# Nine of eleven chunks of a down product in two f32r parts, with GpSimd making six low weight parts

### What is the reference?

```python
# x: [4, 256, 512] float32; attention and a three-expert layer come first,
# the gated layer below is third, a second three-expert layer comes last
def gated(x, w_gate, w_up, w_down):          # I = 1376, H = 512
    s = silu(einsum('bsh,ih->bsi', x, w_gate))
    _, idx = top_k(-abs(s), I // 2)          # the smaller half of each row ...
    s = s.at[rows, idx].set(0.0)             # ... is set to zero
    s = s * einsum('bsh,ih->bsi', x, w_up)
    return einsum('bsi,hi->bsh', s, w_down)  # the down product

x = x + attention(layernorm(x), ...)
x = x + experts(layernorm(x), ...)
x = x + gated(layernorm(x), ...)
x = x + experts(layernorm(x), ...)
```

### What does the change do?

Chunks 0 to 8 of the down product are split into a high and a low part, where chunks 5 to 7 were; chunks 9 and 10 stay in f32. VectorE copies the turned product with other operations, nine for each row instead of seven. In `down`, the matmuls with the high product come ahead of those with the low product. VectorE makes the high parts of nine chunks of the weight and the low parts of the last three of them; GpSimd makes the low parts of the first six. The new tiles take the place of a part of the DMA scratch, which is set to 1,024 bytes.

```diff
@@ -267,6 +267,11 @@
         pickout = sb("pickout", [P, 1 + LADDER], F32)
 
 
+        NSPLIT, NEARLY = 9, 6
+        wd_hi_first = sb("wd_hi_first", [P, NEARLY, D], F32R)
+        prodT_low_first = sb("prodT_low_first", [P, NEARLY, P], F32R)
+
+
         arena = at[0]
         W = 4 * KC * D * E
         LATE = 2 * W
@@ -343,8 +348,6 @@
         aT_lo = sb("aT_lo", [P, 2, KC, P], F32R)
         assert at[0] <= arena + G_AT
 
-        SPLIT = slice(5, 8)
-        NSPLIT = SPLIT.stop - SPLIT.start
         at[0] = past_hT
         hT_all = sb("hT_all", [P, 2, KC, P], F32, hT_lo_at)
         wg_end_hi = [sb(f"wg_end_hi{c}", [P, IT], F32R) for c in range(2)]
@@ -352,11 +355,9 @@
         mlp_size_main = sb("mlp_size_main", [P, I], F32)
         mlp_prod = sb("mlp_prod", [P, I], F32)
         mlp_flag = sb("mlp_flag", [P, I], BF16)
-        prodT_at = at[0]
-        prodT = sb("prodT", [P, IC, P], F32)
-        prodT_hi = sb("prodT_hi", [P, NSPLIT, P], F32R, prodT_at + 4 * SPLIT.start * P)
-
-        prodT_low = [sb("prodT_low0", [P, NSPLIT - 1, P], F32R)]
+        prodT_hi = sb("prodT_hi", [P, NSPLIT, P], F32R)
+        prodT_end = sb("prodT_end", [P, IC - NSPLIT, P], F32)
+        prodT_low_middle = sb("prodT_low_middle", [P, 2, P], F32R)
         assert at[0] <= arena + G_AT, at[0] - arena - G_AT
 
 
@@ -374,14 +375,14 @@
 
         wg_end_hi += [sb(f"wg_end_hi{2 + n}", [P, IT], F32R, arena + (G_AT, 0)[n] + MAIN + TAIL) for n in range(2)]
         wu_end_hi = sb("wu_end_hi", [P, KC, IT], F32R, b2_at)
-        prodT_low.append(sb("prodT_low1", [P, 1, P], F32R, bias_proj_at))
+        prodT_low_last = sb("prodT_low_last", [P, 1, P], F32R, bias_proj_at)
         wu_hi = sb("wu_hi", wide_shape, F32R, arena + W)
 
         wd_at = arena + LATE + W - 4 * IC * D
         wdT = sb("wdT", [P, IC, D], F32, wd_at)
-        wd_lo = sb("wd_lo", [P, NSPLIT, D], F32R, wd_at + 4 * SPLIT.start * D)
-        wd_hi = sb("wd_hi", [P, NSPLIT, D], F32R, wd_at - 4 * NSPLIT * D)
-        assert SPLIT.start > 4 and SPLIT.stop == 8
+        wd_lo = sb("wd_lo", [P, NSPLIT, D], F32R, wd_at)
+        wd_hi_rest = sb("wd_hi_rest", [P, NSPLIT - NEARLY, D], F32R, wd_at - 4 * (NSPLIT - NEARLY) * D)
+        assert NSPLIT == 9 and NEARLY == 6 and IC == 11
         assert MAIN + TAIL + 4 * IT <= W and 4 * IC * D <= W and TAIL <= 4 * E * D
 
 
@@ -394,7 +395,15 @@
         hT_hi_third = sb("hT_hi_third", [P, KC, P], F32R)
         hT_all_third = sb("hT_all_third", [P, KC, P], F32, at[0])
         hT_lo_third = sb("hT_lo_third", [P, KC, P], F32R)
-        assert at[0] <= wd_at - 4 * NSPLIT * D
+        assert at[0] <= wd_at - 4 * (NSPLIT - NEARLY) * D
+
+        def down_high(c):
+            return wd_hi_first[:, c, :] if c < NEARLY else wd_hi_rest[:, c - NEARLY, :]
+
+        def product_low(c):
+            if c < NEARLY:
+                return prodT_low_first[:, c, :]
+            return prodT_low_middle[:, c - NEARLY, :] if c < NSPLIT - 1 else prodT_low_last[:, 0, :]
 
         def size_rows(n):
             return (mlp_s_main, mlp_size_main) if n % 2 == 1 else (mlp_s_next, mlp_size_next)
@@ -471,7 +480,7 @@
                          hT_low=sig("mlp_hT_low", 1), gate=sig("mlp_gate", 1), up=sig("mlp_up", 2),
                          silu=sig("mlp_silu", 1), size=sig("mlp_size", 1), probe=sig("mlp_probe", 2 + 3 * len(STEPS)),
                          pick=sig("mlp_pick", 7), check=sig("mlp_check", 1), mask=sig("mlp_mask", 2), prod=sig("mlp_prod", 2),
-                         slow=sig("mlp_slow", SLOW), prodT_ps=sig("mlp_prodT_ps", 3), prodT=sig("mlp_prodT", 7),
+                         slow=sig("mlp_slow", SLOW), prodT_ps=sig("mlp_prodT_ps", 3), prodT=sig("mlp_prodT", 9),
                          y_ps=sig("mlp_y_ps", 1), y_add=sig("mlp_y_add", 1))
         gate_in, b2_here = sem("gate_in"), sem("b2_here")
 
@@ -753,6 +762,10 @@
             mlp_low(1)
             mlp_low(2)
             norm_rstd(norm3, T - 1)
+            pool.wait_ge(wd_high, 1)
+            for c in range(NEARLY):
+                nc.gpsimd.tensor_tensor(wd_lo[:, c, :], wdT[:, c, :], wd_hi_first[:, c, :].bitcast(F32),
+                                        ALU.subtract).then_inc(wd_low, 1)
             for n in range(T):
                 if n >= 1:
                     norm_rstd(norm4, n - 1)
@@ -1636,29 +1649,30 @@
                 need(dve, mlp.y_add, n, 1)
                 norm_stats(norm4, n)
 
-            def split_product(n, chunks_ps):
-                nc.vector.tensor_copy(prodT_hi[:, :, :], chunks_ps).then_inc(mlp.prodT.sem, 1)
-                need(dve, mlp.prodT, n, 2)
-                for low, part in zip(prodT_low, (slice(0, NSPLIT - 1), slice(NSPLIT - 1, NSPLIT))):
-                    nc.vector.tensor_tensor(low[:, :, :], chunks_ps[:, part, :], prodT_hi[:, part, :].bitcast(F32),
-                                            ALU.subtract).then_inc(mlp.prodT.sem, 1)
-
             def keep_product(n):
-                for k in range(3):
-                    need(dve, mlp.prodT_ps, n, k + 1)
-                    chunks = min(4, IC - 4 * k)
-                    if k == 2 and I % P:
-                        chunks -= 1
-                    turned_ps = ps[:, PROD_BANK[k], :].rearrange("p (c t) -> p c t", t=P)
-                    if k == 1:
-                        split_product(n, turned_ps[:, SPLIT.start - 4:SPLIT.stop - 4, :])
-                        chunks = SPLIT.start - 4
-                    nc.vector.tensor_copy(prodT[:, 4 * k:4 * k + chunks, :], turned_ps[:, 0:chunks, :]
-                                          ).then_inc(mlp.prodT.sem, 1)
-                    if k == 2:
-                        m = I - I // P * P
-                        nc.vector.tensor_copy(prodT[0:m, IC - 1, :], ps[0:m, PROD_BANK[2], chunks * P:(chunks + 1) * P]
-                                              ).then_inc(mlp.prodT.sem, 1)
+
+                def turned_ps(k):
+                    return ps[:, PROD_BANK[k], :].rearrange("p (c t) -> p c t", t=P)
+
+                def low(dst, chunks_ps, cs, done):
+                    need(dve, mlp.prodT, n, done)
+                    nc.vector.tensor_tensor(dst, chunks_ps, prodT_hi[:, cs, :].bitcast(F32), ALU.subtract
+                                            ).then_inc(mlp.prodT.sem, 1)
+
+                need(dve, mlp.prodT_ps, n, 1)
+                nc.vector.tensor_copy(prodT_hi[:, 0:4, :], turned_ps(0)).then_inc(mlp.prodT.sem, 1)
+                low(prodT_low_first[:, 0:4, :], turned_ps(0), slice(0, 4), 1)
+                need(dve, mlp.prodT_ps, n, 2)
+                nc.vector.tensor_copy(prodT_hi[:, 4:8, :], turned_ps(1)).then_inc(mlp.prodT.sem, 1)
+                low(prodT_low_first[:, 4:6, :], turned_ps(1)[:, 0:2, :], slice(4, 6), 3)
+                low(prodT_low_middle[:, :, :], turned_ps(1)[:, 2:4, :], slice(6, 8), 3)
+                need(dve, mlp.prodT_ps, n, 3)
+                nc.vector.tensor_copy(prodT_hi[:, 8:9, :], turned_ps(2)[:, 0:1, :]).then_inc(mlp.prodT.sem, 1)
+                nc.vector.tensor_copy(prodT_end[:, 0:1, :], turned_ps(2)[:, 1:2, :]).then_inc(mlp.prodT.sem, 1)
+                low(prodT_low_last[:, :, :], turned_ps(2)[:, 0:1, :], slice(8, 9), 6)
+                m = I - I // P * P
+                nc.vector.tensor_copy(prodT_end[0:m, 1, :], ps[0:m, PROD_BANK[2], 2 * P:3 * P]
+                                      ).then_inc(mlp.prodT.sem, 1)
 
             dve.wait_ge(bits_set, BITS + 1 + LADDER)
             dve.wait_ge(wu_here, 32)
@@ -1672,9 +1686,10 @@
             nc.vector.tensor_tensor(wu_end_lo[:, :, :], wu_end_raw[:, :, :], wu_end_hi[:, :, :].bitcast(F32),
                                     ALU.subtract).then_inc(wu_low, 1)
             dve.wait_ge(wd_here, 32)
-            nc.vector.tensor_copy(wd_hi[:, :, :], wdT[:, SPLIT, :]).then_inc(wd_high, 1)
-            dve.wait_ge(wd_high, 1)
-            nc.vector.tensor_tensor(wd_lo[:, :, :], wdT[:, SPLIT, :], wd_hi[:, :, :].bitcast(F32),
+            nc.vector.tensor_copy(wd_hi_first[:, :, :], wdT[:, 0:NEARLY, :]).then_inc(wd_high, 1)
+            nc.vector.tensor_copy(wd_hi_rest[:, :, :], wdT[:, NEARLY:NSPLIT, :]).then_inc(wd_high, 1)
+            dve.wait_ge(wd_high, 2)
+            nc.vector.tensor_tensor(wd_lo[:, NEARLY:, :], wdT[:, NEARLY:NSPLIT, :], wd_hi_rest[:, :, :].bitcast(F32),
                                     ALU.subtract).then_inc(wd_low, 1)
             router = Router(route2, 0, CHECK_BANK, 8)
             search(0)
@@ -2120,32 +2135,47 @@
                     last.then_inc(mlp.prodT_ps.sem, 1)
 
             def down(n):
-                for c in range(4):
-                    if c == 0:
-                        need(pe, mlp.prodT, n, 1)
-                    nc.tensor.matmul(ps[:, Y_BANK, :], prodT[:, c, :], wdT[:, c, :], start=(c == 0), stop=False)
+
+                def high_rows(cs):
+                    for c in cs:
+                        for w in (down_high(c), wd_lo[:, c, :]):
```

(53 more changed lines are left out.)

### What did one profiled run look like?

How to read it: one execution, slowest core, us unless ns; L and a number is a source line. 1 busy time by engine, 2 the same in 40 slices (tenths; PEclk the granted TensorE clock), 3 DMA queues, 4 the chain that set the end, 5 groups by cost and what they waited for, 6 DMA issues and landing times.

```text
span 671.8 us, 10382 instructions
## 1 busy us (share of the span) xinstructions
PE 639.3 (95%) x3872; PEld 493.9 (74%) x3872; DVE 490.0 (73%) x947; ACT 343.6 (51%) x539; POOL 90.9 (14%) x185
## 2 busy tenths in 40 slices
PE   4988999989998999999999899999999999999997
PEld 4866678669666677887778767867767776788776
DVE  6756595697589789986789765484575898987656
ACT  4313635623524765342278997485583926344221
POOL 4411002102100111100124000100100140200000
PEclk9989999999999999999999999999999999999999
DMA  8395513331743413000054000000002306000000
GB/s 283 96 255 192 153 50 93 101 95 51 237 125 115 187 40 130 0 1 1 0 182 157 0 1 1 0 1 0 1 0 67 123 9 227 13 19 17 17 31 32
DMA packets 31908, 52.15 MB, mean 78 GB/s; under 512 B 3449, under 2 KB 17148, under 8 KB 30303
## 3 DMA queue, kind: packets, MB, share of 16 engines
q1 hardware_dynamic: 31282, 49.84, 22.9%
q10 hardware_dynamic: 576, 1.64, 1.1%
HBM read 42.87 MB, written 8.40 MB: 76 GB/s over the span
## 4 chain that ended last, share of the span: by engine, by line
PE 82%; DVE 10%; ACT 4%; DMA 1%; ACTq 1%; issue 1%; POOL 1%; SPq 0%; DVEq 0%
PE ps L2062 15%; PE ps L1931 13%; PE ps L1898 13%; PE ps L1761 5%; PE ps L2126 4%; PE ps L2146 4%; DVE nmax L1117 3%; PE ps L1839 3%; PE ps L2135 3%; PE ps L1777 2%; PE ps L1907 2%; PE ps L1829 2%; PE ps L1741 2%; DVE nmax L1114 2%; PE ps L2118 1%; ACT sign_junk L1003 1%
## 5 line engine op out<-in xcount | busy, mean ns | idle before, releaser
L832 ACT ACTIVATE probsT<-ps 128x1536 f32<-128x1536 f32 x32 | 46.2, 1450 | 30.1 <-PE ps L1829 29.9
L872 ACT ACTIVATE funs<-ps 128x512 f32<-128x512 f32 x16 | 9.5, 595 | 88.3 <-PE ps L1900 78.8
L698 POOL TENSOR_SCALAR ln_spread<-ln_moments 128x1 f32<-128x1 f32 x24 | 8.9, 371 | 270.0 <-DVE ln_moments L1189 269.9
L1195 DVE SCALAR_TENSOR_TENSOR junk<-x_sb,gate_row 128x512 f32<-128x512 f32 x48 | 41.0, 854 | 1.0
L1466 DVE SCALAR_TENSOR_TENSOR x_sb<-b_row,coef,x_sb 128x512 f32<-128x512 f32 x48 | 38.0, 792 | 1.8
L1656 DVE COPY prodT<-ps 128x512 f32<-128x512 f32 (+2 forms) x24 | 10.4, 462 | 39.4 <-PE ps L2118 39.4
L1117 DVE TENSOR_REDUCE nmax<-ps 128x4 f32<-128x1024 f32 x32 | 38.8, 1213 | 0.0
L1003 ACT ACTIVATE sign_junk<-mlp_size_next,minus_guess 128x1376 bf16<-128x1376 f32 x24 | 34.6, 1443 | 0.8
L1003 ACT ACTIVATE sign_junk<-mlp_size_main,minus_guess 128x1376 bf16<-128x1376 f32 x24 | 34.6, 1443 | 0.7
L933 ACT CAST aT_hi<-ps 128x512 fp32r<-128x512 f32 x32 | 17.2, 591 | 34.2 <-PE ps L1907 34.2
L691 POOL TENSOR_TENSOR parts<-resid,parts 128x512 bf16<-128x512 f32 x16 | 18.7, 1172 | 101.3 <-ACT parts L807 101.3
(11 more groups left out here) (314 smaller groups left out, 1807.3 us busy)
## 6 DMA issues: line engine op xcount, KB each, us to landing
cuts<-parts SPq DMA_DIRECT2D x16, 384.0 KB, 2.7
qst<-cuts SPq DMA_DIRECT2D x48, 128.0 KB, 2.6
w_first_raw<-in_L_ffn_w SPq DMA_DIRECT2D x6, 1024.0 KB, 7.7
w_second_raw<-in_L_ffn_w SPq DMA_DIRECT2D x6, 1024.0 KB, 8.5
kst<-cuts SPq DMA_DIRECT2D x36, 128.0 KB, 2.7
wqkv_raw<-in_L_attn_a_w_attn SPq DMA_DIRECT2D x3, 1024.0 KB, 8.1
wdT<-in_L_attn_b_w_down SPq DMA_DIRECT2D x1, 2560.0 KB, 9.9
wg_raw<-in_L_attn_b_w_gate SPq DMA_DIRECT2D x1, 2048.0 KB, 8.3
```

The costliest lines, as they stand in the source:

```text
L832: nc.scalar.activation(probsT[:, g % 2, :].rearrange("p (k n) -> p k n", k=3), slot[g % 2], ACT.Exp).then_inc(exp_ok.sem, 1)
L1195: nc.vector.scalar_tensor_tensor(out=junk[:, :], in0=x_sb[:, t, :], scalar=1.0, in1=gate_v[:, 0:D, e], op0=ALU.mult, op1=ALU.mult, accum_o ...
```

### What were the times without the change?

| | before |
|---|---|
| time, median of 3 runs | 673.68 us (673.67 to 673.9) |
| span of the profiled execution | 671.8 us, 10382 instructions |
| TensorE (PE) busy | 639.3 us, 95% |
| VectorE (DVE) busy | 490.0 us, 73% |
| ScalarE (ACT) busy | 343.6 us, 51% |
| GpSimd (POOL) busy | 90.9 us, 14% |
| chain that ended last | PE 82%, DVE 10%, ACT 4% |

### What happened to the run time?

About level: a run takes 0.38% more time than it did.

The changed kernel took 676.12 us (median of 5 runs, 675.86 to 677.17) against 673.68 us before (median of 5). The ratio is 1.0038, with a 95% interval of 1.0027 to 1.0049: slower by 2.4 us.

The account below looks back on a forecast made before the run. The prediction took TensorE to bound the row stages where the change acts, with VectorE's later addition stalling its checks. From 673.7 us, less 0.8 for the first row, plus 7 x 0.1 for the others, it got 673.6 us, range 671.8 to 675.6.

Parts of the forecast that it names:

- TensorE's work shrinks by 0.95 us in each row: Eight rows, six more chunks each: 0.70 us per chunk in f32r instead of 0.86, 7.7 us less TensorE work in all.
- VectorE's copies cost about 1.1 us more in each row.: VectorE's keeping of each row's product: nine operations of about 3.6 us, where it took 2.46 us before.
- The small check matmul of each row waits for VectorE's addition and eats the gain, a row comes out 0 to 0.2 us longer.: In the five rows with logit rows, the later addition stalls TensorE's check about 0.9 us, cancelling its 0.95 us gain.
- Its slack of 1.16 us: In the kernel before, the time from VectorE's addition ending at 448.89 to TensorE's check matmul at 450.05.
- The last two rows behave nearly the same.: The last two rows, with weight splitting in VectorE's stream, come out nearly like the five rows with logit rows.
- Only the first row keeps its gain, about 0.8 us, as its search waits for ScalarE.: The first row alone stays about 0.8 us shorter, since its search waits for ScalarE anyway.
- GpSimd's six low parts and the larger casts fit into idle time of the first search.: In the first search, GpSimd's low weight parts and the larger casts fit into idle time, with no cost in the sum.
- sentence on the other side: Nine operations cost 1.5 us more and GpSimd slows VectorE's first search 0.5 us: near 676.5 us; slower by over 0.2%, 0.22.

### Why was the prediction wrong?

The forecast was 673.6 us, in a range of 671.8 to 675.6, most likely no change; the kernel took 676.12 us, slower by 0.38%. The main cause of the loss is GpSimd's new work: while its six subtractions ran, VectorE's first search was slower, TensorE's wait for it grew from 1.62 to 3.20 us, and in the profiled execution TensorE's clock fell to half behind that wait. With the six subtractions taken out and all else kept, the kernel took 672.98 us, 3.1 us less.

- **TensorE's work shrinks by 0.95 us in each row** (in each of six more chunks, three f32r matmuls of 0.233 us replace two f32 entries of 0.43 us). Right: the stretch from the turning to the next up product shrank by 0.97 us.
- **VectorE's copies cost about 1.1 us more in each row.** Right: 3.51 against 2.46 us, 1.05 more.
- **The small check matmul of each row waits for VectorE's addition and eats the gain, a row comes out 0 to 0.2 us longer.** Right from row 1's check to row 6's: from the check of row 2 to that of row 3 it took 26.17 us before and 26.24 after, with a wait of 1.00 us where 0.9 was forecast. The size was in part luck: the forecast's own terms, a stall of 0.89 us less a gain of 0.95, give a row 0.06 us shorter. Its slack of 1.16 us was too large. In the kernel before, the addition ended at 448.89 and the check started at 449.98, 1.09 us later, and 0.14 us pass between the addition's end and a check that waits for it, so 0.95 us was left, and 1.05 us of longer copies gives the 0.1 us. With the addition moved ahead of the logit rows the changed kernel took 671.56 us; the same move made the old kernel no faster (674.24 against 673.78 us).
- **The last two rows behave nearly the same.** A little off: the check of row 7 waited 0.54 us where those of rows 2 to 6 waited 1.0, and so came 0.40 us nearer. Its slack was a little larger (1.24 us in the kernel before), and one 128x9 operation of its search, which took 0.77 us in the kernel before beside GpSimd, took 0.23 us. The last row lost its gain, as forecast (a distance of 3.09 at its check, 3.2 at the end).
- **Only the first row keeps its gain, about 0.8 us, as its search waits for ScalarE.** It kept 1.0 us: the distance between the two traces went from 4.04 to 3.05. The reason holds for the kernel before, where that search waited 2.60 us for ScalarE; in the changed kernel, which came to it later by the loss ahead of it, that search did not wait. Together the rows are worth -1.0 + 0.44 - 0.4 + 0.1 = -0.9 us, and the kernel without GpSimd's subtractions shows that sum as a whole: 672.98 - 673.78 = -0.8 us.
- **"GpSimd's six low parts and the larger casts fit into idle time of the first search."** This is the step that failed. VectorE had 2.11 us of idle time there, and the larger casts alone did fit, with 0.45 us left. The six subtractions did not: they slowed the VectorE operations with two inputs in SBUF that ran beside them by 2.13 us, of which about 1.6 us reached TensorE. The prediction priced GpSimd's work as if the two engines were independent. In its sentence on the other side it allowed half a microsecond for this, a third of the true size.
- **The clock was not in the sum at all.** In the profiled execution it cost 1.57 us (6.47 us for the 24 matmuls behind the wait, against 4.90 before). When TensorE did 12 needless matmuls in the wait, the kernel took 674.40 us, 1.7 us less than without them. The Trainium skill, "TensorE: Matmul & The Clock Gate", section "What's actually happening", says that activity is what releases the throttle; this trace agrees, with a clock of 1.00 before the wait, 0.50 behind it, and 1.00 again from 386 us.

The parts add up: 1.6 us of wait and 1.6 us of clock, less 0.8 us that the rows gained, is 2.4 us, and 2.44 us was measured. What stays open is how often the clock falls there: with the addition moved, one profiled execution had the same wait of 3.2 us and kept its clock. The mean clocks of the timed runs do not settle it. They were 0.992 to 0.997 in the five runs of the changed kernel, so each had a fall somewhere, but 24 of 29 runs of the kernel before lie in the same range, and in its trace the fall stands between 30 and 40 us (mean clock 0.83 there). That the medians moved by 1.7 us when the wait was filled, about what one fall cost in the trace, suggests that it is usual.

### What carries over to other kernels?

A saving on the busiest engine counts only up to the next semaphore that another engine sets; here 0.97 us a row was saved, and a check with about 1 us of slack, whose producer got 1.05 us more work, gave it back. Where an idle engine is given work, look at what runs beside it: the price is in the neighbour's operations with two SBUF inputs, it is paid where that neighbour is already waited for, and it can often be read from a place in the trace where the two engines already overlap. A wait of some microseconds on TensorE should be priced with a chance of a slower clock behind it, and moving one short operation ahead in the producer's order (here the addition) can be worth more than the change itself: it took the changed kernel from 676.12 to 671.56 us.

### What did the runs show of the hardware?

- GpSimd subtractions of 128x512 took 1.26 to 2.79 us beside VectorE (median 1.60), and six of them 10.97 us. One in the kernel before, beside operations of VectorE with one input, took 1.28 us; six of those would be 7.7 us (an estimate). So GpSimd lost about 3.3 us while VectorE's three two-input operations ran, which take 1.76 + 1.65 + 0.23 = 3.64 us when alone.
- Those three grew by 0.97, 0.65 and 0.51 us, so the cost does not follow their own length. Together with GpSimd's loss this reads as two engines that wait for each other; no run here was made to show it.
- A wait of 3.2 us on TensorE was followed by a granted clock of 0.50 in one profiled execution and by 1.00 in another; after a wait of 1.62 us (kernel before) and one of 0.42 us (wait filled with 12 more matmuls) it stayed at 1.00.
